# Two-layer cross-attention decoder: operand stacks stored block by block, values made between the keys, VectorE's layer 1 preparation placed inside the attention of layer 0

## The edit

Every block of a stack gets its own stretch of DRAM, and its parts are ordered so that three transfers store it (a part that occurs more than once is repeated by the source's view). All keys of layer 0 are loaded ahead of the query stage, for which the float32 keys of layer 1 move to the first query buffer. The first query block is loaded ahead of the store of the last one. The values of layer 0 are made in four portions between the key blocks, and so are VectorE's statistics for the layer norm; the layer 1 key products run one block ahead of the query blocks. VectorE's split of the layer 1 keys and its dequantisation are cut into four parts, each done after one of the first four groups of layer 0; the 16 mask tiles are looked through in the other twelve groups, the last two tiles after the last group.

```diff
-Q_PART = (0, 0, 1, 1, 0, 2)
-K_PART = (0, 1, 0, 1, 2, 0)
+Q_PART = (0, 0, 0, 1, 1, 2)
+K_PART = (0, 1, 2, 0, 1, 0)
+RUNS = ((0, 3, 0), (3, 2, 1), (5, 1, 2))
 STACK = DK * len(Q_PART)
 PASSES = (("k", 0), ("q", 0), ("q", 1))
-CHUNKS = 8
-CW = KPAD // CHUNKS
+CHUNKS = DC * QB
+SPAN = KW // 32
...
-        k_stack = region(K0, V0 - K0, BF16).rearrange("p (h n) -> p h n", h=H)
+        k_stack = region(K0, V0 - K0, BF16).rearrange("p (b h n) -> p b h n", b=QB, h=H)
...
-        k1_first = region(K0 + H * KPAD // 4, QB * DC * KW).rearrange("p (i j n) -> p i j n", i=QB, j=DC)
-        k1_sq = [region(K0 + 3 * H * KPAD // 8 + DC * KW // 2 * i, DC * KW // 2, BF16).rearrange("p (j n) -> p j n", j=DC) for i in range(2)]
+        k_parts = [w_ffn[:, 3 * DC * QW // 2 * i:3 * DC * QW // 2 * i + 3 * DC * KW // 2].bitcast(BF16).rearrange("p (c j n) -> p c j n", c=NPART, j=DC)
+                   for i in range(2)]
+        k1_first = region(Q0, QB * DC * KW).rearrange("p (i j n) -> p i j n", i=QB, j=DC)
+        k1_sq = [t.bitcast(BF16).rearrange("p (j n) -> p j n", j=DC) for t in (region(Q0 + QB * DC * KW, DC * KW // 2), k_piece[:, 0:DC * KW // 2])]
...
-        stack_dram = {(l, w): nc.dram_tensor(f"stack_{w}{l}", [STACK + NPART, H, S if w == "q" else KPAD], BF16, kind="Internal").ap()
+        stack_dram = {(l, w): nc.dram_tensor(f"stack_{w}{l}", [QB, STACK + NPART, H, QW if w == "q" else KW], BF16, kind="Internal").ap()
...
-            def store_rows(dram, table, first, width, source, name):
-
-                for c, part in enumerate(table):
-                    to = dram[DK * c:DK * c + DK, :, first:first + width].rearrange("d (h j) n -> (d h) j n", j=DC)
-                    sp.dma_start(to, source[:, part, :, 0:width]).then_inc(sem(name), 16)
+            def rows_of(stack, first, count):
+                return stack[DK * first:DK * (first + count), :, :].rearrange("(c d) (h j) n -> (d h) c j n", d=DK, j=DC)
 
             def store_block(n):
                 w, l = PASSES[n // QB]
                 blk, b = n % QB, n % 2
+                stack = stack_dram[l, w][blk]
                 sp.wait_ge(sem("split_done"), n + 1)
-                width = QW if w == "q" else KW
-                store_rows(stack_dram[l, w], Q_PART if w == "q" else K_PART, blk * width, width, parts[b], f"parts_stored_{b}")
+                for first, count, part in RUNS:
+                    if w == "q":
+                        source = parts[b][:, part:part + 1, :, :].to_broadcast([P, count, DC, QW])
+                    else:
+                        source = k_parts[b][:, 0:count, :, :]
+                    sp.dma_start(rows_of(stack, first, count).rearrange("p c j n -> p c (j n)"),
+                                 source.rearrange("p c j n -> p c (j n)")).then_inc(sem(f"parts_stored_{b}"), 16)
                 if w == "q":
                     sp.wait_ge(sem("shift_split"), QB * l + blk + 1)
-                    sp.dma_start(stack_dram[l, "q"][STACK:STACK + NPART, :, blk * QW:blk * QW + QW].rearrange("c h n -> h c n"),
-                                 shift_parts[:, b, :, :]).then_inc(sem(f"shift_stored_{b}"), 16)
-
-            def load_keys(l, groups):
-                for g in groups:
-                    sp.dma_start(k_stack[0:STACK + NPART, 4 * g:4 * g + 4, :], stack_dram[l, "k"][:, 4 * g:4 * g + 4, :]).then_inc(sem(f"k_loaded_{g}"), 16)
+                    sp.dma_start(stack[STACK:STACK + NPART, :, :].rearrange("c h n -> h c n"), shift_parts[:, b, :, :]).then_inc(sem(f"shift_stored_{b}"), 16)
+
+            def load_keys(l):
+                for g in range(HG):
+                    sp.dma_start(k_stack[0:STACK + NPART, :, 4 * g:4 * g + 4, :], stack_dram[l, "k"][:, :, 4 * g:4 * g + 4, :].rearrange("b r h n -> r b h n")
+                                 ).then_inc(sem(f"k_loaded_{g}"), 16)
 
             def load_q(l, qb, slot):
-                sp.dma_start(q_ring[0:STACK + NPART, slot, :, :], stack_dram[l, "q"][:, :, ds(qb * QW, QW)]).then_inc(sem(f"q_loaded{l}_{slot}"), 16)
+                source = stack_dram[l, "q"][qb] if isinstance(qb, int) else stack_dram[l, "q"][ds(qb, 1)].rearrange("a r h n -> (a r) h n")
+                sp.dma_start(q_ring[0:STACK + NPART, slot, :, :], source).then_inc(sem(f"q_loaded{l}_{slot}"), 16)
 
             def store_k1(i):
                 sp.wait_ge(sem("k1_copied"), DC * i + DC)
@@ -324,19 +331,38 @@
             def load_chunk(m):
                 if m >= 2:
                     sp.wait_ge(sem("k1_split"), m - 1)
-                sp.dma_start(chunk[m % 2], k1_dram[:, m // 2, :, m % 2 * CW:m % 2 * CW + CW]).then_inc(sem(f"chunk_loaded_{m % 2}"), 16)
-
-            def first_queries(l):
-
-                n = QB * (l + 1)
-                for b in range(2):
-                    sp.wait_ge(sem(f"parts_stored_{b}"), STORED * (n // 2 + 1))
-                    sp.wait_ge(sem(f"shift_stored_{b}"), 32 * l + 16)
-                    if b == 1:
-                        sp.wait_ge(sem("split_done"), n + QB)
-                        sp.wait_ge(sem("squares_done"), n + QB)
-                        sp.wait_ge(sem("shift_split"), QB * (l + 1))
-                    load_q(l, b, b)
+                sp.dma_start(chunk[m % 2], k1_dram[:, m // DC, m % DC, :]).then_inc(sem(f"chunk_loaded_{m % 2}"), 16)
+
+            def store_chunk(m):
+                sp.wait_ge(sem("k1_split"), m + 1)
+                for first, count, _ in RUNS:
+                    sp.dma_start(rows_of(stack_dram[1, "k"][m // DC], first, count)[:, :, m % DC, :], chunk_parts[m % 2][:, 0:count, :]
+                                 ).then_inc(sem(f"chunk_stored_{m % 2}"), 16)
+
+            def queries(l):
+
+                for i in range(QB):
+                    n = QB * (l + 1) + i
+                    store_block(n)
+                    if l == 0 and i < QB - 1:
+                        store_k1(i + 1)
+                    if i == QB - 2:
+                        if l == 0:
+                            sp.wait_ge(sem("k1_stored"), 16 * QB)
+                            sp.wait_ge(sem("k1_sq_done"), QB)
+                        sp.wait_ge(sem("parts_stored_0"), STORED * (n // 2))
+                        sp.wait_ge(sem("shift_stored_0"), 32 * l + 16)
+                        load_q(l, 0, 0)
+                sp.wait_ge(sem("parts_stored_1"), STORED * (n // 2))
+                sp.wait_ge(sem("shift_stored_1"), 32 * l + 16)
+                sp.wait_ge(sem("squares_done"), n + 1)
+                load_q(l, 1, 1)
+
+            def look_at(first, until):
+                for tile in range(first, until):
+                    for half, (at, size) in enumerate(PIECES):
+                        sp.wait_ge(sem("mask_seen"), tile * 2 + half + 1)
+                        sp.dma_start(piece_i[:, 0:size], mask_t[:, tile, at:at + size]).then_inc(sem("piece_loaded"), 16)
...
             def fast_attention(l):
                 for qb in range(2, QB):
-                    if l == 0:
-                        look_through_mask(qb - 2)
                     sp.wait_ge(sem(f"scores_done{l}"), (qb - 1) * UNITS)
                     load_q(l, qb, qb % 2)
-                if l == 0:
-                    with sp.Fori(QB - 2, QB) as qb:
-                        look_through_mask(qb)
+                    if l == 0:
+                        look_at(*((0, 5) if qb == 2 else (5, T)))
...
-            load_keys(0, (0, 1))
-            for i in range(QB):
-                store_block(QB + i)
-                store_k1(i)
-            first_queries(0)
-            sp.wait_ge(sem("k1_stored"), 16 * QB)
-            sp.wait_ge(sem("k1_sq_done"), QB)
-            load_keys(0, (2, 3))
+            load_keys(0)
+            store_k1(0)
+            queries(0)
+            load_chunk(0)
+            load_chunk(1)
             for b in range(2):
                 sp.wait_ge(sem(f"parts_stored_{b}"), STORED * QB)
                 sp.wait_ge(sem(f"shift_stored_{b}"), 16 * QB // 2)
             sp.dma_start(ffn_nat, a["ffn"]).then_inc(sem("ffn_loaded"), 16)
-            load_chunk(0)
-            load_chunk(1)
             for m in range(CHUNKS):
-                sp.wait_ge(sem("k1_split"), m + 1)
-                store_rows(stack_dram[1, "k"], K_PART, m * CW, CW, chunk_parts[m % 2], f"chunk_stored_{m % 2}")
+                store_chunk(m)
...
                 products(n)
                 if n:
                     squares(n - 1)
+                else:
+                    pe.wait_ge(sem("wv0_loaded"), 16)
+                values(0, 3 * n, 3 * n + 3 if n < QB - 1 else KT)
             squares(QB - 1)
-            pe.wait_ge(sem("wv0_loaded"), 16)
-            values(0)
             for l in range(2):
                 fold_bias(l)
+            pe.wait_ge(sem("w_loaded"), 32)
+            k1_products(0)
             pe.wait_ge(sem("bo_made"), 2)
+            k1_squares(0)
             turn_tokens("a0")
-            pe.wait_ge(sem("w_loaded"), 32)
             pe.wait_ge(sem("tokens_copied"), T // 2 + 2)
```

(121 more changed lines are left out.)

## The program it belongs to

```python
def _L0_xattn_ref(q, k, v, Wq, bq, Wk, bk, Wv, bv, Wo, bo):
    qh = _split_heads(q @ Wq + bq)
    kh = _split_heads(k @ Wk + bk)
    vh = _split_heads(v @ Wv + bv)
    logits = jnp.einsum('bhqd,bhkd->bhqk', qh, kh) * scale
    weights = jax.nn.softmax(logits, axis=-1)
    out = jnp.einsum('bhqk,bhkd->bhqd', weights, vh)
    ...
    return concat @ Wo + bo

x = x + _L0_xattn_ref(_layernorm(x), ctx_1024, ctx_1024, ...)
x = x + _L0_ffn_ref(_layernorm(x), w_gate, w_up, w_down)    # 4-bit block weights, 16-bit activations
x = x + _L1_xattn_ref(_layernorm(x), ctx_1024, ctx_1024, mask, ...)
x = x + _L1_ffn_ref(_layernorm(x), ...)                      # 8 experts, top 2
```

## The kernel as it stood

| | before |
|---|---|
| median of 3 runs | 1664.95 us (1661.73 to 1668.05) |
| the profiled execution's own time | 1662.98 us |
| its span in the trace | 1661.1 us |
| TensorE busy | 1304.8 us (79%) |
| ScalarE busy | 1023.1 us (62%) |
| VectorE busy | 636.7 us (38%) |
| chain that ended last | PE 69%, DVE 9%, ACT 5%, DMA 5% |

### Profiler output for the unedited kernel

One profiled execution on the slowest core, in us unless ns is written; L12 is line 12 of the kernel. 1 busy time (PEld: TensorE's weight loads), 2 busy tenths in 40 slices (PEclk: granted clock), 3 DMA queues, 4 the chain that ended last, 5 costly groups with the idle time before them and its releaser, 6 DMA issues.

```text
span 1661.1 us, 30041 instructions
## 1 busy us (share of the span) xinstructions
PE 1304.8 (79%) x12278; PEld 588.3 (35%) x12279; DVE 636.7 (38%) x886; ACT 1023.1 (62%) x1255; POOL 129.6 (8%) x156
## 2 busy tenths in 40 slices
PE   6839399999999599414758999999995408999970
PEld 3413133333333344303623333333332404666640
DVE  4342734333333633787461123313334701222213
ACT  3529299999999233782058999999994102222210
POOL 0130000000000000000040000000000070001026
PEclk8969699999999599656878999999998558999995
DMA  8276422121101000103055010100002421111114
GB/s 281 99 233 173 128 61 81 31 71 41 42 21 41 12 0 0 42 0 127 0 166 194 2 41 2 41 2 2 2 2 101 204 95 45 44 44 44 47 45 136
DMA packets 73057, 113.86 MB, mean 69 GB/s; under 512 B 17906, under 2 KB 60914, under 8 KB 71731
## 3 DMA queue, kind: packets, MB, share of 16 engines
q1 hardware_dynamic: 66376, 92.49, 17.3%
q0 software_dynamic: 6272, 18.94, 3.4%
q10 hardware_dynamic: 290, 0.70, 0.1%
HBM read 70.68 MB, written 41.74 MB: 68 GB/s over the span
## 4 chain that ended last, share of the span: by engine, by line
PE 69%; DVE 9%; ACT 5%; DMA 5%; POOL 4%; issue 4%; SPq 3%; DVEq 0%; POOLq 0%; ACTq 0%
PE ps L652 22%; PE ps L665 20%; PE ps L805 8%; PE ps L759 5%; PE ps L822 4%; PE ps L772 3%; DMA w_in<-k 2%; POOL xs L498 2%; PE ps L679 2%; POOL arena L513 2%; SPq L300 1%; PE ps L592 1%; PE ps L814 1%; DVE amax L1380 1%; DVE arena L1379 1%
## 5 line engine op out<-in xcount | busy, mean ns | idle before, releaser
L996 ACT ACTIVATE streams<-ps 128x1024 f32<-128x1024 f32 x832 | 765.7, 1235 | 55.6 <-PE ps L652 54.9
L652 PE MATMUL ps<-arena 99*32 99x512 bf16 x6656 | 466.0, 384 | 30.9 <-DMA arena<-stack_q 30.8
L665 PE MATMUL ps<-streams,arena 128*32 128x512 f32 x3328 | 432.1, 595 | 29.0 <-DVE streams L1248 28.1
L652 PEld LDWEIGHTS ps<-arena 99*32 99x32 bf16 x6656 | 153.9, 96 | 438.7 <-ACT streams L996 210.9
L805 PE MATMUL ps<-arena,streams 128*128 x312 | 142.9, 601 | 2.5 <-ACT streams L1051 2.5
L665 PEld LDWEIGHTS ps<-streams,arena 128*32 128x32 f32 x3328 | 100.7, 111 | 116.7 <-issue 29.4
L1248 DVE COPY streams<-ps 128x512 f32<-128x512 f32 x32 | 22.1, 691 | 277.6 <-PE ps L665 276.4
L1483 DVE TENSOR_TENSOR streams<-ps,streams 128x512 f32<-128x512 f32 x39 | 27.0, 691 | 224.2 <-ACT streams L1064 224.2
L1251 DVE RECIPROCAL streams<-streams 128x512 f32<-128x512 f32 x32 | 107.3, 3353 | 1.1
L1064 ACT ACTIVATE streams<-ps 128x512 f32<-128x512 f32 x39 | 23.3, 597 | 122.9 <-PE ps L805 122.9
L759 PE MATMUL ps<-streams 128*128 x192 | 82.7, 593 | 0.4 <-ACTq L1017 0.4
(11 more groups left out here) (207 smaller groups left out, 1192.9 us busy)
## 6 DMA issues: line engine op xcount, KB each, us to landing
arena<-stack_q SPq DMA_DIRECT2D x8, 1584.0 KB
stack_q<-w_ffn SPq DMA_DIRECT2D x48, 256.0 KB, 2.9
arena<-stack_k SPq DMA_DIRECT2D x8, 1287.0 KB
stage<-in_mask_Bx1xSxS_if SPq DMA_DIRECT2D x16, 400.5 KB, 3.2
stage<-in_mask_Bx1xSxS_if SPq DMA_DIRECT2D x16, 400.0 KB, 3.2
stack_k<-w_ffn SPq DMA_DIRECT2D x24, 208.0 KB, 2.4
xs<-w_ffn POOLq DMA_DIRECT2D x1, 4992.0 KB, 23.5
streams<-xs SPq DMA_DIRECT2D x39, 128.0 KB, 2.0
```

Of the source, the lines that this page charges most:

```text
L652: last = mm(ps[32 * c:32 * c + 32, 2 * b + i, :], k_stack[0:STACK + NPART, h, P * k + 32 * c:P * k + 32 * c + 32], q_ring[0:STACK + NPART, ...
L665: last = mm(ps[32 * i:32 * i + 32, 6 + g % 2, :], v_aug[:, k, g // 2 * 4 + i, g % 2 * DK:g % 2 * DK + 32], ring[:, (2 * t + i // 2) % RING ...
L996: nc.scalar.activation(ring[:, n % RING, :], ps[:, 2 * (n % 3):2 * (n % 3) + 2, :].rearrange("p b n -> p (b n)"), ACT.Exp, scale=DK ** -0. ...
```

## Timing with the edit

The edit saved 2.7% of the run time.

| | before | after |
|---|---|---|
| median | 1665.67 us (1661.73 to 1668.05, 4 runs) | 1619.63 us (1618.58 to 1623.09, 4 runs) |
| ratio | | 0.973, 95% interval 0.9705 to 0.9754 |
| span of the profiled execution | 1661.1 us | 1617.3 us |

A forecast was written before the change was run, and what follows sets the result against it. Where the change acts, TensorE was taken to be limited by what it waits for, not its own work. Terms -28 - 26 - 8 + 9 - 4 = -57 us gave 1608 us, range 1590 to 1632.

The forecast's parts named there:

- the query term: TensorE's wait ahead of both layers' first scores: earlier first query load and keys gain 26 of 30.8 us.
- fewer transfers: Query stages: fewer transfers may give 4 us.
- The forecast of 28 us for the stall: Layer 0, TensorE's wait for VectorE's first group: with the preparation behind the groups, the 28.1 us go.
- No new stall behind the groups: Layer 0 attention: a part's about 12.5 us plus the group's some 7 fit under TensorE's up to 28 us per group.
- the way to 1668 us: Strongest way to no gain: parts waiting for chunks overrun a group by 15 us, four new stalls; no separate chance given.
- Values between the keys: Layer 0 values, 13.4 us on the chain: they share ScalarE with the keys, so 8 us are gained.
- Two mask tiles behind the last group: End of layer 0's attention: two more pieces at 4.5 us ahead of the last additions, 9 us lost.

## Review

### Why the range held and the query term did not

The forecast was 57 us off (1608 us); measured were 46 us (1619.63 us). The direction and the range held; one term of the sum was much too large. The traces account for 43.8 us: 30.4 for the stall, 15.1 for the queries, 5.4 for the values, 8.6 lost to the mask, and 1.4 elsewhere. The forecast had 28, 26, 8, 9 lost, and 4 for fewer transfers.

**Main cause.** TensorE no longer waits for VectorE to read its first group of layer 0. Before, VectorE split the layer 1 keys and dequantised weights first and read that group at 200.32 us, while TensorE stood still for 28.1 us; after, it reads it at 135.12 us and TensorE's wait is gone. VectorE's rows, before and then after:

```profile
200.32 0.69 DVE L1248 COPY streams<-ps 128x512 f32<-128x512 f32 x1 [1.14 <-issue]
```
```profile
135.12 0.69 DVE L1288 COPY streams<-ps 128x512 f32<-128x512 f32 x1 [30.94 <-PE ps L683]
```

With only the preparation moved behind the groups (and the mask with it), the kernel before took 1632.10 us: 32.5 of the 46 us. The stall cost more than its length, since over the 28 us around it (175 to 203 us), in which TensorE was busy for 1.84 us, the granted clock was 0.53, near the lower of its two levels (1.2 of 2.4 GHz), and the work after it began slowly. The stretch's row has TensorE's busy time first and the granted clock third from the end:

```profile
175.00:203.00 28.00, 1.84 (x12) 0.58 (x16) 21.70 (x23) 0.16 (x1) 0.00 (x0) 0.53 0.51 137
```

The kernel before, in its chain of waits: the first eight weighted products after the stall, and eight some 6 us later:

```profile
201.16 1.93 PE ps L665 x8
...
207.75 0.86 PE ps L665 x8
```

**The forecast of 28 us for the stall: right in size (30.4 us in the traces), too simple in its reason.** It took the whole stall as the price of the preparation's place. With the preparation put back ahead of the attention, the changed kernel took 1632.47 us, so the place is worth only 12.8 us once the other parts are in. In that run VectorE gets its data at 128.0 us and reads the first group at 170.20 us, 30 us earlier than before. Before, SyncE spent from 105.13 to 122.43 us issuing the first two query loads and half of the keys; only then, at 122.6 us, came the weights' load, which took 30.5 us. With the preparation put back, all keys were issued ahead of the query stage, and the weights' load was issued at 113.8 us and took 14.2 us (in the changed kernel itself 112.0 and 17.0 us). The early query load is not what does it: with that load back behind the last store, the weights still landed at about 132 us (issued at 105.7 us, 26.3 us). Whether it is the place of the key loads or the layout was not separated. The preparation's place alone takes 32.5 us off and the rest of the change alone 32.1 us (from 1664.56 us), together they take 46: both shorten the same wait, and the shares do not add.

**No new stall behind the groups: right.** The first part ran from 140.81 to 151.15 us (10.3 us, where the forecast had 12.5, read from a stretch that also held a third pass over the weights and 4.7 us of waiting for chunks), and VectorE then stood idle 7.8 us for the next group; none of the four parts waited for a chunk, so the way to 1668 us that was named did not happen.

**The step that failed: 26 of the 30.8 us of waiting for queries.** It was 15.5 us (30.8 to 15.3). The forecast counted nearly the whole wait as gained because the first queries are loaded before the last store and the keys before that; it did not work out when that load is issued and when it lands. It landed 9.1 us after VectorE's verdict on which path to run in layer 0 (99.04 to 108.15 us) and 2.7 us after it in layer 1 (832.36 to 835.04 us), and TensorE waited 10.4 and 4.9 us for it. "Ahead of the last store" was true in the program, but SyncE works through its waits in order: in layer 0 the load stood behind the wait for GpSimd's shift of the third block (it makes the last three rows of the block's stack; until 96.2 us) and a store of 2.5 us, and then took 9.0 us itself. What was gained came from the order: with the load back behind the last store the kernel took 1635.01 us, 15.4 us more. But the rest of the wait is not simply to be had: with the load issued ahead of that shift, TensorE waited 8.3 us less, and the median fell by 2.6 us, to 1617.00 us, which is within the spread. There the load was issued 4.6 us earlier and landed 4.9 us earlier in layer 0, and the first scores came by just as much; the rest of the shorter wait is a wait that began later. VectorE's verdict came 2.3 us later in that run, and 2.0 us of this were there at 90.91 us, before the load was issued at 94.50 us, so they are not the load's doing; their cause is open.

**Values between the keys: 8 forecast, 5.4 measured** up to the first query products. Up to the end of the values it was 9.2 us (45.96 us before, 36.74 after): the portions fill stretches of the key blocks in which TensorE had waited 4.4 and 3.2 us for ScalarE. About 4 us then went to the first block of layer 1 key products and its copies, which now stand ahead of the layer norm on the chain (3.00 us on TensorE, then ScalarE); the forecast had left this out. No run had this part alone.

**Two mask tiles behind the last group: 9 forecast, 8.6 measured** as the longer way from the last group to the variance (26.9 against 18.3 us). A kernel with one tile there took 18.3 us.

**Fewer transfers: 4 forecast, without a row to price it by; none seen.** The issue of a block's parts fell from about 3.9 to 2.2 us, but in layer 1 the stretch from the variance to the verdict stayed (44.5 us before, 44.6 after). ScalarE still stood idle ahead of the last two blocks there, 6.3 and 3.5 us before, 5.5 and 3.6 us after; what holds the stretch was not isolated.

### What to carry to other kernels

When an engine in the middle of a pipeline has other work first, put that work in portions behind the units the others wait for, and check that each portion fits between two units. Before pricing an early load, read in the issuing engine's queue which waits stand ahead of it, and price it by when it lands, not by the idle time named after it: here 8.3 us less waiting went with a landing 4.9 us earlier in layer 0 and a median 2.6 us lower. Two parts of a change that shorten one wait are not to be added; a run with one part alone and one with it undone show the overlap.

### What the hardware showed beyond that

GpSimd's subtraction in the shift took 2.72 us for the third block and 1.14 us for the last. GpSimd's timeline after, third and last block:

```profile
90.41 2.72 POOL L483 TENSOR_TENSOR arena<-arena,w_ffn 16x512 f32<-16x512 f32 x1
...
96.87 1.14 POOL L483 TENSOR_TENSOR arena<-arena,w_ffn 16x512 f32<-16x512 f32 x1
```

VectorE in the same stretch, and its cast of the same size in layer 1:

```profile
90.92 1.20 DVE L1156 TENSOR_TENSOR arena<-arena,w_ffn 128x1024 f32<-128x1024 f32 x1
92.15 1.53 DVE L1157 CAST w_ffn<-arena 128x1024 bf16<-128x1024 f32 x1
...
804.97 0.69 DVE L1157 CAST w_ffn<-arena 128x1024 bf16<-128x1024 f32 x1
```

Where the two overlap, GpSimd's operation is 1.6 us longer and VectorE's cast 0.8 us longer than in the rows without the other. From its start to GpSimd's next one the subtraction took 2.78 and 1.20 us, the same difference. The third block's whole shift took 6.5 us (89.72 to 96.23) and the last one's 3.7 us (96.19 to 99.89), and the query load waited for the longer one. The Trainium skill's page "SBUF — State Buffer", section "SBUF: two separate sides", says that VectorE and GpSimd share one pair of SBUF ports as an exclusive lock, which a VectorE operation with two SBUF inputs needs as well, and that the loser waits for the whole instruction. The longer subtraction agrees with a lock. By the recorded starts GpSimd's subtraction came first (90.41 against 90.92 us), yet it was the longer one, and VectorE's two-input operation took its usual time (1.20 us; 1.23 us at 803.71 us, with GpSimd idle). Which of the two held the ports first can't be read from these records, and the cause of the longer cast stays open.
